# A GNN layer on one core: the ELU stage starts with the six groups that are still on chip

## Chip, cores and metric

The kernel runs on one core of one Trainium2 chip. The metric is the device time of one execution, in microseconds (us). All tensors are float32.

## What is computed

The layer has 6250 nodes and 200,000 edges, with 128 channels each. The edges are sorted by their target `dst`. What matters here:

```python
h    = relu(layernorm(x))                               # per node
z    = concat([h[src], edge_attr], axis=1) @ w1.T + b1  # per edge
e    = elu(batchnorm(z, bn1_w, bn1_b))                  # mean and variance over all 200,000 edges
s    = segment_sum(e, dst, 6250)                        # and cnt, the number of edges of each node
agg  = s / maximum(cnt, 1)
out  = concat([h, agg], axis=1) @ w2.T + b2
return x + elu(batchnorm(out, bn2_w, bn2_b))
```

The first batch norm needs statistics over all edges, so `z` of every edge must be complete before the first ELU. That splits the work into an edge stage, an ELU stage and a node stage.

## The kernel before

**Groups.** 512 edges (128 rows of 4) are a group. There are 390 full groups (`FULL`) and a tail of 320 edges, so `GROUPS` is 391. Three groups are a chunk (`H = 3`), one transfer of 768 KB; there are 130 chunks. Twelve groups (`U = 12`) are a turn of the ELU stage: 32 full turns (`TURNS`) and a short one of six groups (`SHORT`), then the tail. Two groups are a pair, the unit in which the ELU stage works; a turn has six pairs, counted q = 0 to 5.

**Edge stage.** For each group, SyncE (SP) loads the edge features, TensorE (PE) transposes them (L839), ScalarE (ACT) copies them (L1056), PE multiplies (L851) and adds the gathered rows of the node table (L871). GpSimd (POOL) issues the gathers, four for each group (L698). ACT writes `z` to the edge value buffer `z_buf` (`keep_z`, L1065), six groups deep (`EB = 6`), and VectorE (DVE) adds it to the statistics (L1269). SP stores each finished chunk to `z_dram` (`store_z`, L483). `e_buf` is the buffer of the loaded features, also six groups deep.

**ELU stage.** `zi_buf` is a name for the twelve groups of `e_buf` and `z_buf` together. SP loads the stored chunks back into it (`load_z`, L579), chunk c of a turn into groups 3c to 3c+2. Chunks 0 and 1 of the first turn fall in `e_buf`, and are loaded as soon as the last features are transposed; chunks 2 and 3 fall in `z_buf`, so SP first stores the last chunk and the tail (`store_rest`, L562), waits until all is stored, and loads then. POOL applies the batch norm (L733), PE transposes (L923), ACT takes the exponential (L1147), DVE makes the ELU (`elu`, L1377), and PE sums over the edges of a node by a product with a one-hot matrix (L934), which DVE has built (`sum_hot`, L1313). ACT copies the sums (L1155), PE turns them (L944), and DVE adds each group's window of 48 nodes to the table `agg` (`add_window`, L1392).

**What `add_window` does on DVE.** It reads the first node of the group's window from `base_row` into a register (`value_load`, L1388), waits for the turned window (L1389) and for the addition before it (L60), and works out the address in the table. In the loop over turns (`Fori`) all of these numbers are register expressions of the turn number. DVE's order for each pair is: `elu` of pair q, `add_window` of the first group of pair q-3, `sum_hot` of pair q+1, `add_window` of the second group of pair q-3.

**Counts.** During the ELU stage's first turn the edge counts are inverted: SP takes them out to DRAM and in again (L585, L587), DVE inverts them after its third `elu` (L1397 to L1401), and SP writes them out (L589). SP issues no load of the second turn before that.

**Order.** Every engine has a program of its own, written out by hand and tied to the others by semaphores. The edge stage is fully unrolled. In the ELU stage POOL is unrolled too; PE, ACT and DVE have the first turn unrolled, a loop over turns 1 to 31 (`edge_turns`, L410), and the short turn unrolled; SP has two loops. If a window could be wider than 48 nodes, another branch (`Else`) is taken; it is not with these inputs.

Of the kernel before, what the change touches and what calls it, by code (L numbers as in the profile page):

```python
# [21 lines left out]
F32 = mybir.dt.float32  # L22
# [8 lines left out]
ds = bass.ds  # L31

P = 128
# [38 lines left out]
def gnn_kernel(nc, x, src, dst, edge_attr, w1, b1, bn1_w, bn1_b, w2, b2, bn2_w, bn2_b, out):  # L72
# [95 lines left out]
    with ExitStack() as ctx:  # L168
# [81 lines left out]
        high_now = sb_over("high_now", rest_base, [P, LC], F32)  # L250
        node_hot = [node_hot_a[:, i, :] for i in range(3)] + [node_hot_b[:, i, :] for i in range(RING - 6)] + [node_hot_c[:, i, :] for i in range(3)]
# [138 lines left out]
        def count(it, s):  # L390

            return it * U + s

# [52 lines left out]
        def _(sp):  # L446
# [110 lines left out]
            store_z(CHUNKS - 2)  # L557

            def store_rest():
                store_z(CHUNKS - 1)  # L560
                z_complete(GROUPS)
                sp.dma_start(z_dram[CHUNKS, :, 0:TAIL_E], z_buf[:, 0, 0:TAIL_E]).then_inc(z_out[0], 16)  # L562

            def all_z_stored():
                sp.wait_ge(z_out[0], 16 * (CHUNKS // 2 + 1))
                sp.wait_ge(z_out[1], 16 * (CHUNKS // 2))

            def load_z(it, c):
                if isinstance(it, int) and it == 0 and c == 0:  # L570
                    sp.wait_ge(e_turned, GROUPS)
                    for landed in z_out:
                        sp.wait_ge(landed, 16 * U)
                if isinstance(it, int) and it == 0 and c == 2:
                    store_rest()
                    all_z_stored()
                    sp.wait_ge(z_counted, GROUPS)
                wait(sp, lin_ready, (it - 1) * PU + -(-(c * H + H) // 2))
                sp.dma_start(zi_buf[:, c * H:(c + 1) * H, :].rearrange("p a b -> p (a b)"),  # L579
                             z_dram[ds(it * CU + c, 1), :, :].rearrange("n p f -> (n p) f")).then_inc(z_in[c], 16)  # L580
# [13 lines left out]
            def turn_c(it, groups):  # L594
# [5 lines left out]
                if isinstance(it, int) and it == 0:  # L600
                    sp.wait_ge(cnt_added, GROUPS + 1)
                    invert_counts()

# [9 lines left out]
            with sp.If(wide < WIN):  # L613
# [9 lines left out]
                sp.wait_ge(lin_ready, (TURNS - 1) * PU + -(-(SHORT + 1) // 2))  # L623
                sp.dma_start(zi_buf[:, SHORT, 0:TAIL_E], z_dram[CHUNKS, :, 0:TAIL_E]).then_inc(z_in[SHORT // H], 16)
            with sp.Else():
# [6 lines left out]
                all_z_stored()  # L632
# [30 lines left out]
        def _(pool):  # L663
# [61 lines left out]
            def line(it, q, groups, cols):  # L725
                m = it * PU + q
                for c in sorted({2 * q // H, (2 * q + groups - 1) // H}):
                    pool.wait_ge(z_in[c], 16 * (it + 1))
# [820 lines left out]
```

## Time and profile before

| what | value |
|---|---|
| median of 3 runs | 2305.76 us (2304.03 to 2305.95) |
| the profiled execution's own time | 2302.57 us |
| its span, first to last instruction | 2300.8 us |
| mean granted TensorE clock | 0.976 |
| PE, share of the span busy | 93% |
| DVE | 84% |
| POOL | 69% |
| ACT | 55% |

The shares are averages over three stages. The edge stage lasts until about 1790 us of the span, the ELU stage from there to about 2246 us, the node stage to the end. A busy PE need not be PE at its peak.
### The profile page before, as it was taken

The page shows a single profiled execution, that of the slowest core. Times are in us where ns is not written, and L with a number is a line of the kernel's source. Part 1 is how long each engine was busy: PE and PEld are TensorE (multiplying, and loading weights), DVE is VectorE, ACT ScalarE, POOL GpSimd, SP SyncE. Part 2 cuts the span into 40 slices and gives each one's busy share as a digit, 9 for nine tenths or more (in the row PEclk, how much of TensorE's full clock was granted, in tenths as well). Part 3 has the DMA queues.
Part 4 walks back from the last instruction along what each step waited for, and adds up shares of the span by engine and source line. Part 5 has one row for each costly group of instructions (what it writes and reads, how often), then busy time and mean ns, then how long its engine had stood idle before and what let it go on. Part 6 is the DMA issues. An engine that isn't in the chain of part 4 may idle for free.

```text
span 2300.8 us, 55994 instructions
## 1 busy us (share of the span) xinstructions
PE 2137.6 (93%) x14141; PEld 1563.3 (68%) x14141; DVE 1923.2 (84%) x3707; ACT 1260.7 (55%) x1934; POOL 1595.6 (69%) x1647
## 2 busy tenths in 40 slices
PE   5799999999999999999999999999996799999996
PEld 4567666767666676667666666667664688888883
DVE  6779888988888888889888888889875688888886
ACT  5556555555555555556555555555542455555554
POOL 5777777777777777777777777777777455555543
PEclk9999999999999999999999999999997799999997
DMA  7555555655555565555555555555554677777741
GB/s 206 167 175 180 183 182 169 188 169 182 187 183 175 176 188 169 182 178 182 179 182 183 173 181 187 170 182 186 174 171 149 241 251 251 256 244 254 246 160 56
DMA packets 180264, 431.13 MB, mean 187 GB/s; under 512 B 38666, under 2 KB 67978, under 8 KB 180023
## 3 DMA queue, kind: packets, MB, share of 16 engines
q1 hardware_dynamic: 132664, 336.44, 43.0%
q0 software_dynamic: 44512, 91.15, 15.2%
q8 instruction: 79, 1.29, 0.2%
q14 instruction: 161, 1.32, 0.2%
q10 hardware_dynamic: 2848, 0.92, 0.2%
HBM read 318.71 MB, written 109.66 MB: 186 GB/s over the span
## 4 chain that ended last, share of the span: by engine, by line
POOL 56%; PE 21%; issue 19%; DMA 2%; DVE 1%; ACT 1%; DVEq 0%; POOLq 0%; SPq 0%; ACTq 0%
POOL edge_buf L698 56%; PE ps L934 8%; PE ps L923 8%; PE ps L944 2%; DMA edge_buf<-p_table,src_idx 2%; PE ps L998 1%; PE ps L999 0%; DVE edge_buf L1210 0%; PE ps L871 0%; ACT edge_buf L1195 0%; DMA w_all<-in_L_gnn_w 0%; ACT edge_buf L1197 0%; PE ps L887 0%; PE ps L886 0%; PE ps L851 0%
## 5 line engine op out<-in xcount | busy, mean ns | idle before, releaser
L698 POOL DMA_INDIRECT edge_buf<-p_table,src_idx x1391 | 1322.4, 951 | 434.2 <-issue 418.8
L1065 ACT ACTIVATE edge_buf<-ps,vecs 128x512 f32<-128x512 f32 x391 | 268.8, 688 | 721.4 <-PE ps L871 678.8
L1281 DVE TENSOR_SCALAR node_hot_a<-ps,node_id 128x512 fp32r<-128x512 f32 x571 | 406.4, 744 | 54.1 <-PE ps L887 52.8
L1281 DVE TENSOR_SCALAR node_hot_c<-ps,node_id 128x512 fp32r<-128x512 f32 x566 | 402.8, 744 | 49.8 <-PE ps L887 46.1
L851 PE MATMUL ps<-edge_buf,wT 128*128 128x512 f32 x708 | 396.1, 642 | 2.8 <-ACT edge_buf L1065 2.7
L871 PEld LDWEIGHTS ps<-ident,edge_buf 128*128 128x128 f32 x1401 | 171.1, 144 | 312.6 <-DMA edge_buf<-p_table,src_idx 186.9
L733 POOL TENSOR_SCALAR edge_buf<-edge_buf,bn_k 128x1024 f32<-128x1024 f32 x196 | 234.1, 1195 | 206.9 <-PE ps L923 193.6
L1147 ACT ACTIVATE edge_buf<-ps,minus_one 128x1024 f32<-128x1024 f32 x196 | 217.9, 1112 | 190.9 <-PE ps L923 190.9
L871 PE MATMUL ps<-ident,edge_buf 128*128 128x128 f32 x1401 | 221.4, 281 | 94.0 <-DMA edge_buf<-p_table,src_idx 93.4
L1281 DVE TENSOR_SCALAR node_hot_b<-ps,node_id 128x512 fp32r<-128x512 f32 x380 | 273.8, 744 | 37.9 <-PE ps L887 37.9
L1269 DVE BATCH_NORM_STATS2 stats<-edge_buf 128x6 f32<-128x512 f32 x384 | 262.6, 684 | 26.7 <-ACT edge_buf L1065 26.7
L886 PE MATMUL ps<-node_hot_a,p_high 128*128 128x512 f32 x681 | 282.2, 414 | 0.0
L886 PE MATMUL ps<-node_hot_c,p_high 128*128 128x512 f32 x678 | 280.0, 413 | 0.0
L887 PE MATMUL ps<-node_hot_a,p_low 128*128 128x512 f32 x681 | 270.2, 397 | 0.0
L887 PE MATMUL ps<-node_hot_c,p_low 128*128 128x512 f32 x678 | 268.2, 396 | 0.0
L1056 ACT ACTIVATE edge_buf<-ps 128x512 f32<-128x512 f32 x391 | 232.0, 594 | 50.2 <-issue 47.4
L1377 DVE SCALAR_TENSOR_TENSOR edge_buf<-edge_buf,ps 128x1024 f32<-128x1024 f32 x196 | 237.7, 1213 | 15.8 <-ACT edge_buf L1147 10.0
L839 PE MATMUL ps<-ident,edge_buf 128*128 128x128 f32 x1564 | 239.0, 276 | 0.6 <-DVE flag L1253 0.6
L923 PE MATMUL ps<-ident,edge_buf 128*128 128x128 f32 x1564 | 209.5, 278 | 10.5 <-POOL edge_buf L733 8.3
L934 PE MATMUL ps<-edge_buf,one_hot 128*64 128x128 f32 x3128 | 216.8, 281 | 0.4 <-DVE one_hot L1313 0.2
L839 PEld LDWEIGHTS ps<-ident,edge_buf 128*128 128x128 f32 x1564 | 188.4, 143 | 20.3 <-issue 18.6
L934 PEld LDWEIGHTS ps<-edge_buf,one_hot 128*64 128x64 f32 x3128 | 169.2, 138 | 33.5 <-issue 32.6
(125 smaller groups left out, 2937.5 us busy)
## 6 DMA issues: line engine op xcount, KB each, us to landing
edge_buf<-in_edge_attr SPq DMA_DIRECT2D x130, 768.0 KB
z_edges<-edge_buf SPq DMA_DIRECT2D x130, 768.0 KB
edge_buf<-z_edges SPq DMA_DIRECT2D x130, 768.0 KB, 4.3
win_rows<-p_table SPq DMA_DIRECT2D x1920, 0.5 KB
edge_buf<-p_table,src_idx POOLq DMA_INDIRECT x1391
edge_buf<-p_table ACTq DMA_DIRECT2D x1280, 0.5 KB
w_all<-in_src SPq DMA_DIRECT2D x37, 256.0 KB
p_table<-x_sb SPq DMA_DIRECT2D x7, 448.0 KB, 2.7
```

The costliest lines, as they stand in the source:

```text
L698: pool.indirect_dma_start(out=g_buf[0:rows, r % U, k * C:(k + 1) * C], out_offset=None, in_=p_dram[:, :], in_offset=bass.IndirectOffsetOnA ...
L839: last = pe.transpose(edge_bank[n % EDGE_BANKS][:, k * rows:(k + 1) * rows], e_buf[0:rows, n % EB, k * C:(k + 1) * C], ident[0:rows, 0:rows])
L851: pe.matmul(z_bank[:, 0:edges], wT[:, 1, :], t_buf[:, n % NPS, 0:edges], start=True, stop=False)
L871: last = pe.matmul(z_bank[:, k * rows:(k + 1) * rows], gathered, ident[0:rows, 0:rows], start=False, stop=(k == K - 1), is_transpose=True)
L886: pe.matmul(pick_bank[j % 2], p_high[:, a, :], node_hot[order % RING], start=(a == 0), stop=False)
L887: last = pe.matmul(pick_bank[j % 2], p_low[:, a, :], node_hot[order % RING], start=False, stop=False)
L923: last = pe.transpose(pair_bank[q % 2][0:rows, g, k * C:(k + 1) * C], f_buf[:, f + g, k * rows:(k + 1) * rows], ident[:, :])
L934: last = pe.matmul(ps[g * HALF:(g + 1) * HALF, 4, 0:C], one_hot[0:rows, q % NPS, g, k, :], m_buf[0:rows, q % NPS * 2 + g, k * C:(k + 1) * ...
L1065: act.activation(z_buf[:, n % EB, 0:edges], bank[:, 0:edges], ACT.Identity, bias=vecs[:, 5:6]).then_inc(saved, 1)
L1269: dve.bn_stats(own, z_buf[:, n % EB, 0:K * rows_of(n)]).then_inc(z_counted, 1)
L1281: dve.tensor_scalar(node_hot[order % RING], src_bank[j % 2], node_id[:, a:a + 1], None, ALU.is_equal).then_inc(node_hot_dve, 1)
L1377: dve.scalar_tensor_tensor(out=edges, in0=edges, scalar=1.0, in1=ps[0:rows, b:b + groups, :], op0=ALU.min, op1=ALU.max).then_inc(elu_ready, 1)
```

## The change

The last six full groups and the tail are not stored and not loaded again. The ELU stage takes them first, out of `z_buf` and out of a buffer of the tail's own (`late_z`). Turn 0 so begins with groups 384 to 389; the stored groups follow six places later than before: group 0 is in place 6 of turn 0. Chunk c of a turn has become chunk 4*turn + c - 2 of the store, and in turn 0 only c = 2 and 3 are loaded, into `e_buf`. On DVE, `sum_hot` and `add_window` must now read the indices of a group that isn't the running count any more (`group_of`: the count less 6), while the semaphores still count by the running count. DVE has turn 1 unrolled as well, and its loop goes over turns 2 to 31.

```diff
@@ buffers
+        late_z = sb_over("late_z", rest_base, [P, TAIL_E], F32)[:, :]
@@ which group stands in a place of the ELU stage
+        def group_of(it, s):
+            if not isinstance(it, int):
+                return it * U + s - EB
+            place = it * U + s
+            if place < EB:
+                return FULL - EB + place
+            return place - EB if place < FULL else place
@@ SP, end of the edge stage
-            store_z(CHUNKS - 2)
             def store_rest():
+                store_z(CHUNKS - 2)
                 store_z(CHUNKS - 1)
                 z_complete(GROUPS)
-                sp.dma_start(z_dram[CHUNKS, :, 0:TAIL_E], z_buf[:, 0, 0:TAIL_E]).then_inc(z_out[0], 16)
+                sp.dma_start(z_dram[CHUNKS, :, 0:TAIL_E], late_z).then_inc(z_out[0], 16)
...
@@ SP, load_z
-                if isinstance(it, int) and it == 0 and c == 0:
-                    sp.wait_ge(e_turned, GROUPS)
-                    for landed in z_out:
-                        sp.wait_ge(landed, 16 * U)
-                if isinstance(it, int) and it == 0 and c == 2:
-                    store_rest()
-                    all_z_stored()
-                    sp.wait_ge(z_counted, GROUPS)
+                if isinstance(it, int) and it == 0:
+                    if c < EB // H:
+                        return
+                    if c == EB // H:
+                        sp.wait_ge(e_turned, GROUPS)
+                        for landed in z_out:
+                            sp.wait_ge(landed, 16 * U)
                 wait(sp, lin_ready, (it - 1) * PU + -(-(c * H + H) // 2))
-                sp.dma_start(zi_buf[:, c * H:(c + 1) * H, :]...,
-                             z_dram[ds(it * CU + c, 1), :, :]...).then_inc(z_in[c], 16)
+                place = (c * H + EB) % U
+                sp.dma_start(zi_buf[:, place:place + H, :]...,
+                             z_dram[ds(it * CU + c - EB // H, 1), :, :]...).then_inc(z_in[c], 16)
@@ SP, end of turn 0
                     sp.wait_ge(cnt_added, GROUPS + 1)
                     invert_counts()
+                    z_stored(CHUNKS // 2 - 1, CHUNKS // 2 - 1)
+                    sp.wait_ge(z_counted, GROUPS)
@@ SP, after the short turn
-                sp.wait_ge(lin_ready, (TURNS - 1) * PU + -(-(SHORT + 1) // 2))
-                sp.dma_start(zi_buf[:, SHORT, 0:TAIL_E], z_dram[CHUNKS, :, 0:TAIL_E]).then_inc(z_in[SHORT // H], 16)
@@ POOL, the batch norm of a pair
-                for c in sorted({2 * q // H, (2 * q + groups - 1) // H}):
-                    pool.wait_ge(z_in[c], 16 * (it + 1))
+                for c in sorted({2 * q // H, (2 * q + groups - 1) // H}) if groups == 2 else ():
+                    wait(pool, z_in[c], 16 * (it if c < EB // H else it + 1))
...
@@ ACT, keep_z
-                if n % H == 0:
+                if n % H == 0 and n < FULL:
                     wait(act, z_out[n // H % 2], 16 * (n // EB))
...
@@ DVE, sum_hot and add_window
-                    count(it, 2 * q), groups, rows, iota_row).then_inc(hot_ready, 1)
+                    group_of(it, 2 * q), groups, rows, iota_row).then_inc(hot_ready, 1)
             def add_window(it, q, g):
                 n = count(it, 2 * q + g)
-                base = dve.value_load(base_row[0:1, ds(n, 1)], min_val=0, max_val=N - 1)
+                base = dve.value_load(base_row[0:1, ds(group_of(it, 2 * q + g), 1)], min_val=0, max_val=N - 1)
                 dve.wait_ge(win_turned, it * PU + q + 1)
                 wait(dve, win_added, n)
@@ DVE, the ELU stage
-                edge_turns(dve, turn_c)
+                for it in range(2):
+                    turn_c(it, U)
+                with dve.Fori(2, TURNS) as it:
+                    turn_c(it, U)
+                turn_c(TURNS, SHORT)
```

PE and ACT keep their programs of the ELU stage.

## Rows read from the trace of the kernel before

**Rows 1.** Longest waits in 1830 to 2200 us, by engine: us in total, times, longest.
```profile
DVE agg L1392 <- issue: 44.1, 163, 0.4
...
POOL edge_buf L733 <- PE ps L923: 172.7, 166, 1.2
...
ACT edge_buf L1147 <- PE ps L923: 153.9, 166, 1.0
```

**Rows 2.** Timeline of DVE, one turn of the loop: start, us, instruction, idle before.
```profile
1952.40 1.22 DVE L1377 SCALAR_TENSOR_TENSOR edge_buf<-edge_buf,ps 128x1024 f32<-128x1024 f32 x1 [0.19 <-issue]
...
1954.76 1.21 DVE L1377 SCALAR_TENSOR_TENSOR edge_buf<-edge_buf,ps 128x1024 f32<-128x1024 f32 x1
...
1956.84 0.20 DVE L1392 TENSOR_TENSOR agg<-agg,ps 128x48 f32 x1 [0.28 <-issue]
1956.96 1.22 DVE L1377 SCALAR_TENSOR_TENSOR edge_buf<-edge_buf,ps 128x1024 f32<-128x1024 f32 x1
...
1961.14 0.20 DVE L1392 TENSOR_TENSOR agg<-agg,ps 128x48 f32 x1 [0.20 <-issue]
...
1965.84 1.22 DVE L1377 SCALAR_TENSOR_TENSOR edge_buf<-edge_buf,ps 128x1024 f32<-128x1024 f32 x1 [0.19 <-issue]
```

**Rows 3.** Timelines of ACT and PE in the same turn.
```profile
1952.52 1.11 ACT L1147 ACTIVATE edge_buf<-ps,minus_one 128x1024 f32<-128x1024 f32 x1 [0.85 <-PE ps L923]
...
1953.77 1.06 PE L923 MATMUL ps<-ident,edge_buf 128*128 128x128 f32 x8
```

**Rows 4.** DVE's sequencer by line, 1846 to 2200 us: xcount, ns min/median/max.
```profile
L60 DVEq EVENT_SEMAPHORE  x316: 21/21/21, 1846.9 to 2199.8; - x158
...
L1389 DVEq ALU_OP  x54: 40/40/40, 1847.9 to 2199.7; - x54
...
L1313 DVEq FUSED_REGOPS  x158: 81/82/99, 1845.9 to 2197.8; - x158
```

**Rows 5.** DVE's sequencer at line L60, node stage, 2247 to 2268 us.
```profile
L60 DVEq ALU_OP  x6: 40/40/40, 2255.9 to 2266.4; - x6
```

**Rows 6.** Timeline of SP's queue where the ELU stage begins.
```profile
1774.93 0.34 SPq L483 DMA_DIRECT2D z_edges<-edge_buf  x1
...
1779.69 0.80 SPq L579 DMA_DIRECT2D edge_buf<-z_edges  x2
...
1792.17 0.82 SPq L579 DMA_DIRECT2D edge_buf<-z_edges  x2
1793.04 0.31 SPq L585 DMA_DIRECT2D counts<-agg  x1
...
1805.33 0.24 SPq L589 DMA_DIRECT2D inverse_counts<-src_idx  x1
1805.97 0.37 SPq L579 DMA_DIRECT2D edge_buf<-z_edges  x1
```

**Rows 7.** Chain that ended last, where the ELU stage begins: start us, us, what.
```profile
1779.63 6.17 DMA edge_buf<-p_table,src_idx
...
1805.33 2.56 DMA inverse_counts<-src_idx
```

**Rows 8.** Timelines of DVE, PE and POOL around the inversion of the counts.
```profile
1803.23 0.25 DVE L1397 TENSOR_SCALAR src_idx<-src_idx 31x202 f32<-31x202 f32 x1
...
1807.08 1.04 PE L923 MATMUL ps<-ident,edge_buf 128*128 128x128 f32 x8
...
1820.15 1.04 PE L923 MATMUL ps<-ident,edge_buf 128*128 128x128 f32 x8
...
1822.31 1.04 PE L923 MATMUL ps<-ident,edge_buf 128*128 128x128 f32 x8
...
1810.42 1.20 POOL L733 TENSOR_SCALAR edge_buf<-edge_buf,bn_k 128x1024 f32<-128x1024 f32 x1 [8.13 <-DMA edge_buf<-z_edges]
```

**Rows 9.** Timelines of DVE and ACT where turn 2 begins.
```profile
1831.35 1.22 DVE L1377 SCALAR_TENSOR_TENSOR edge_buf<-edge_buf,ps 128x1024 f32<-128x1024 f32 x1 [0.22 <-issue]
...
1829.93 1.11 ACT L1147 ACTIVATE edge_buf<-ps,minus_one 128x1024 f32<-128x1024 f32 x1 [0.93 <-PE ps L923]
```

More of the change, by code:

```diff
@@ L556, in _, with z_stored @@
             sp.dma_start(e_buf[0:TAIL_ROWS, 0, :], e_tail).then_inc(e_in[0], 16)
[L557 removed]
             def store_rest():
+                store_z(CHUNKS - 2)
                 store_z(CHUNKS - 1)
                 z_complete(GROUPS)
[L562 to L567 removed]
+                sp.dma_start(z_dram[CHUNKS, :, 0:TAIL_E], late_z).then_inc(z_out[0], 16)
+            def z_stored(even, odd):
+                sp.wait_ge(z_out[0], 16 * even)
+                sp.wait_ge(z_out[1], 16 * odd)
             def load_z(it, c):
[L570 to L577 removed]
+                if isinstance(it, int) and it == 0:
[5 more added lines that the diff above has]
+                            sp.wait_ge(landed, 16 * U)
                 wait(sp, lin_ready, (it - 1) * PU + -(-(c * H + H) // 2))
[L579 to L580 removed]
+                place = (c * H + EB) % U
+                sp.dma_start(zi_buf[:, place:place + H, :].rearrange("p a b -> p (a b)"),
+                             z_dram[ds(it * CU + c - EB // H, 1), :, :].rearrange("n p f -> (n p) f")).then_inc(z_in[c], 16)
             def invert_counts():
@@ L631, in _ @@
                 store_rest()
-                all_z_stored()
+                z_stored(CHUNKS // 2 + 1, CHUNKS // 2)
                 sp.wait_ge(z_counted, GROUPS)
@@ L726, in line @@
                 m = it * PU + q
-                for c in sorted({2 * q // H, (2 * q + groups - 1) // H}):
-                    pool.wait_ge(z_in[c], 16 * (it + 1))
+                for c in sorted({2 * q // H, (2 * q + groups - 1) // H}) if groups == 2 else ():
+                    wait(pool, z_in[c], 16 * (it if c < EB // H else it + 1))
                 wait(pool, lin_turned, m - NPS + 1)
             def line_now(it, q, groups, cols):
+                place = (2 * q + EB) % U
                 f = q % NPS * 2
                 pool.tensor_scalar(f_buf[:, f:f + 2, :].rearrange("p a b -> p (a b)")[:, 0:cols],
-                                   zi_buf[:, 2 * q:2 * q + 2, :].rearrange("p a b -> p (a b)")[:, 0:cols],
+                                   zi_buf[:, place:place + 2, :].rearrange("p a b -> p (a b)") if groups == 2 else late_z,
                                    bn_k[:, 1:2], bn_k[:, 4:5], ALU.mult, ALU.add).then_inc(lin_ready, 1)
@@ L1064, in keep_z @@
                 bank, saved = (pick_bank[PICKED.index(n) % 2], picked_saved) if n in PICKED else (z_bank, q_saved)
-                act.activation(z_buf[:, n % EB, 0:edges], bank[:, 0:edges], ACT.Identity, bias=vecs[:, 5:6]).then_inc(saved, 1)
+                act.activation(z_buf[:, n % EB, 0:edges] if n < FULL else late_z, bank[:, 0:edges], ACT.Identity, bias=vecs[:, 5:6]).then_inc(saved, 1)
             def spread_sources(j):
@@ L1268, in statistics @@
                     own = stats[:, n, :]
-                dve.bn_stats(own, z_buf[:, n % EB, 0:K * rows_of(n)]).then_inc(z_counted, 1)
+                dve.bn_stats(own, z_buf[:, n % EB, :] if n < FULL else late_z).then_inc(z_counted, 1)
             def match_nodes(order, j, a):
```

## Prediction, made before the result was known

> **What bounds the kernel now.** I read the page first (engine shares, forty slices, chain), then the timelines of all engines from 1740 to 1850 us, where the change is made, and then one turn of the ELU loop, because the change also edits DVE's address arithmetic, and that runs thirty times.
>
> In the loop, look at the waits first [rows 1]. POOL waits for PE (172.7 us) and ACT waits for PE (153.9 us). DVE waits for neither: it has 44.1 us of gaps in front of the addition of a window (L1392), 163 of them, and all are "<-issue". PE has no wait of note, which looks as if PE were the bound. The timeline of one turn says otherwise [rows 2, 3]. DVE's ELU of pair 1 starts at 1954.76, but the exponential that it needs ended at 1952.52 + 1.11 = 1953.63: DVE is 1.1 us late, and not for want of input. PE's next transposes (L923) start at 1953.77, which is 0.15 us after the end of DVE's ELU of pair 0 (1952.40 + 1.22 = 1953.62), whose PSUM banks they write into. So PE follows DVE. A turn of six pairs takes DVE 1965.84 - 1952.40 = 13.44 us, 2.24 us a pair, while PE without that wait does one in 2.16 us, 1820.15 to 1822.31 [rows 8], 12.96 us a turn.
>
 Two gaps show that it sets the pace: the one in front of the second window's addition is 0.28 us in pair 1 and 0.20 us in pair 4 [rows 2]. The code of the two pairs is the same but for one register addition at L1389, which a turn has in pairs 1 and 2 only (54 of them in some 26 turns) [rows 4]. It lies underneath the long ELU instruction, and still the pair is some 0.08 us longer for it. Nothing that DVE's sequencer does in this loop is hidden.
>
> At the start of the ELU stage the chain goes through something else. The last full group's gather, issued at 1779.63, is 6.17 us in landing [rows 7]. Then come the batch norm's scale, the first pairs, and from 1805.33 the inverse counts: SP puts all loads of turn 1 behind L589, so the first goes out at 1805.97 [rows 6] and POOL stands idle for 8.13 us until 1810.42 [rows 8].
>
> **The change, part by part.**
>
> *Stores and loads that go.* Gone are two chunk stores (1774.93 and the one after it), the tail's store, the two chunk loads at 1792.17 [rows 6], and the tail's load. None of them ends a wait on the path. POOL's fourth and fifth pair waited for the loads of 1792.17, but PE was behind POOL there. The load of the tail is issued long before its use. What stalls PE in turn 1 is the loads from 1805.97 on, and these stay. SP could send the counts out when they are added, some 4 us before 1793.04; but DVE inverts them at 1803.23, directly after its third ELU [rows 8], by its program's order and not by the counts' arrival. So SP comes free at 1805.33 as before. The new `z_stored` and `z_counted` waits stand in front of the load of 1805.97; all are long satisfied: at the 0.08 us that an instruction of DVE's sequencer costs (above), three are 0.24 us at most, and the second load of the turn, which is what comes late there, hangs on the inverse counts' landing and not on SP. I take +0.1.
>
> *The gathers.* The store of 1774.93 competes with the last gathers. Without it the end of the edge stage can come a little sooner. But the 6.17 us gather of [rows 7] is issued at the same moment as the two chunk loads of 1779.69 [rows 6], and these stay. Bounds: 0.5 us later (the loads, moved forward with `e_turned`, meet the gather earlier) to 3.6 us sooner (if it landed as fast as the inverse counts, 2.56 us [rows 7]). I take -0.2, near the row that stays.
>
> *The register arithmetic of DVE, thirty turns.* Before, `add_window` had one number n = 12*it + s for the read of `base_row` and for the wait on `win_added`. Now the read takes n - 6 and the wait takes n. Constants are folded into one addition, so it is two additions in place of one. Counting over a turn: of the twelve calls, three find the wait's value already in a register (12*it itself, and 12*it + 2 and + 4, which `sum_hot` now makes one pair earlier); nine need an addition of their own. It falls between the wait on `win_turned` and that on `win_added`. Up to now the first of two such waits rode on the address arithmetic and the other one was an EVENT_SEMAPHORE of 21 ns [rows 4]. Where a register operation stands between two waits, as in the node stage's loop, it carries the first one itself, as an ALU_OP of 40 ns [rows 5], and no EVENT_SEMAPHORE is left. So I expect nine times 40 - 21 = 19 ns, 171 ns a turn. Four FUSED_REGOPS change length by one operation (two longer, two shorter, 4 to 18 ns each by the spread at L1313 [rows 4]); I take -7 ns together. That is 164 ns a turn, and all of it is on the path, since DVE's sequencer is. Thirty turns: +4.9 us.
>
> Bounds of this term: if the additions hide, 0; nothing lets it fall below that. If each is an instruction more with its wait kept apart, it costs what pair 1 pays against pair 4, 0.08 us: 9 x 0.08 x 30 = +21.6 us. I stay near 5, by the rows of the node stage.
>
> The Trainium skill has a rule that speaks for the lower bound: "Perfetto Trace Analysis", section Sequencer Loop, says that the sequencer pushes engine instructions into a queue and goes on, and carries out control instructions itself; the waiting is done behind it. Read so, register work costs an engine nothing while the engine has an instruction of over a microsecond to do. By that the term would be 0 and the sum some 4.9 us lower; by [rows 2] the queue runs empty in each pair, and the work counts in full.
>
> *Turn 1 of DVE unrolled.* It has no register expressions, so DVE keeps up with PE. It did so nearly before: in turn 2 its first ELU starts at 1831.35, the exponential having ended at 1829.93 + 1.11 = 1831.04 [rows 9]. The 0.31 us of that lateness goes: -0.3. Below it the turn cannot fall, PE sets it.
>
> *Sum.* 4.9 - 0.3 - 0.2 + 0.1 = +4.5 us. The profiled execution took 2302.57 us (span 2300.8 and 1.8 around it), so one like it would take 2307.1. The median of the runs shown stands 3.2 us above that execution: 2305.76 + 4.5 = 2310.3 us.
>
> **Rivals.**
>
> *A. The additions are hidden or fused away.* For it: DVE's long ELU instruction. Against: the gaps of 0.28 and 0.20 us. Time: 2305.76 - 0.4 = 2305.4.
>
> *B. Separate instructions.* Nine ALU_OPs a turn on top of the EVENT_SEMAPHOREs. For it: the pattern of L1389 in the loop. Against: [rows 5]. Time: 2305.76 + 21.6 - 0.4 = 2327.
>
> *C, the other side: the stall in turn 1 goes.* PE needs from 1807.08 to 1820.15 for three pairs, 13.1 us in place of 3 x 2.16 = 6.5 [rows 8]. If turn 1's loads were out in time, 6.6 us would be saved: 2305.76 + 4.5 - 6.6 = 2303.7, faster than before. Place: SP's queue between 1793.04 and 1805.97. It decides from the point where the first load of turn 1 is issued 4.5 us earlier, before 1801.5. For it: the counts can go out four microseconds sooner, and 1.5 MB of loads no longer stand beside them. Against: DVE's place for the inversion, 1803.23, doesn't move, and SP waits for it. The Trainium skill would give the gathers and count transfers something here ("DMA: Bandwidth & Descriptors", section Latency and other measured facts: a lighter load on HBM makes the fixed cost of a DMA smaller); the rows have it as the 6.17 us of one gather, but what loads the queues at that moment is not what is taken out.
>
> **How the numbers follow.** Forecast 0.62, A 0.13, B 0.10, C 0.10, something unforeseen 0.05. The forecast's own range is 2308.3 to 2312.3 (1.5 to 2 us either way for the fused lengths and the gathers). The range for 8 in 10 takes in A and C: 2303.2 to 2313.5; B is left out, with half of the unforeseen. About 0.2%, 4.6 us, can be told from no change; the forecast's +4.5 stands on that edge, so half of its chance counts as slower (0.31) and half as the same. Slower: 0.31 + 0.10 (B) + 0.02 = 0.43. Faster: part of C and of the unforeseen, 0.07. Same: 0.50.
>
> **What would show it.** In the profile after: at L60, fewer DVE EVENT_SEMAPHOREs (3 of 12 a turn left) and some nine ALU_OPs of 40 ns a turn; a turn of DVE's loop at 13.60 us in place of 13.44; PE's L923 still 0.15 us behind DVE's ELU; the gap in front of the second L1392 20 ns longer in each pair. At the start: POOL's first L733 within 0.5 us of 1793.2, L589 at about 1805.3, POOL idle some 8 us up to 1810.5, and turn 2 of DVE beginning 0.3 us sooner. I am wrong if the turn stays at 13.44 (A) or comes to 14.1 or more (B), or if L589 or the first load of turn 1 moves by more than a microsecond (C).

## The result, and the profile after

The changed kernel takes 2314.78 us (median of 9 runs, 2308.48 to 2318.92), the one before 2306.26 us (9 runs beside it, 2304.03 to 2310.13). The ratio is 1.0032, 95% interval [1.002, 1.0044]: slower by some 7 us, and outside the predicted range, above its upper end. (The ratio, set on the 2305.76 us that the prediction started from, would give 2313.1, just inside that end of 2313.5.) A second set of runs of the same kernel (e1 below) gave 1.0037 [1.0023, 1.005].

Page of the changed kernel: span, busy time and the transfer queue that the stores and loads use.

```profile
span 2306.7 us, 55953 instructions
...
PE 2140.4 (93%) x14141; PEld 1560.4 (68%) x14141; DVE 1925.9 (83%) x3707; ACT 1260.2 (55%) x1934; POOL 1593.8 (69%) x1647
...
q1 hardware_dynamic: 131800, 332.97, 41.5%
```

No engine is busier than before in a way that explains 6 us of span (2306.7 against 2300.8), and less is moved, as intended. The time is not in the busy shares, so look at one turn of the ELU loop on DVE (lines are ten further down: L1377 is L1387, L1392 is L1402, L1313 is L1323, L923 is L933). The rows answer to [rows 2].

```profile
1951.28 1.22 DVE L1387 SCALAR_TENSOR_TENSOR edge_buf<-edge_buf,ps 128x1024 f32<-128x1024 f32 x1 [0.30 <-issue]
...
1955.77 0.20 DVE L1402 TENSOR_TENSOR agg<-agg,ps 128x48 f32 x1 [0.31 <-issue]
1955.89 1.21 DVE L1387 SCALAR_TENSOR_TENSOR edge_buf<-edge_buf,ps 128x1024 f32<-128x1024 f32 x1
...
1958.09 0.21 DVE L1402 TENSOR_TENSOR agg<-agg,ps 128x48 f32 x1 [0.38 <-issue]
1958.21 1.22 DVE L1387 SCALAR_TENSOR_TENSOR edge_buf<-edge_buf,ps 128x1024 f32<-128x1024 f32 x1
...
1960.22 0.21 DVE L1402 TENSOR_TENSOR agg<-agg,ps 128x48 f32 x1 [0.21 <-issue]
...
1965.08 1.22 DVE L1387 SCALAR_TENSOR_TENSOR edge_buf<-edge_buf,ps 128x1024 f32<-128x1024 f32 x1 [0.30 <-issue]
```

A turn is 1965.08 - 1951.28 = 13.80 us, before it was 13.44 in [rows 2]. Thirty of them are the loss: from the first ELU of turn 2 to that of the last, short turn it is 414.0 us against 403.2. Two places carry most of it. The gap in front of the turn's first ELU is 0.30 in place of 0.19 us, and the pair from 1955.89 to 1958.21 takes 2.32 us, where before it took 2.18 (from 1956.96 in [rows 2] to the ELU below). The other pairs are longer by a few hundredths only.

```profile
1959.14 1.21 DVE L1377 SCALAR_TENSOR_TENSOR edge_buf<-edge_buf,ps 128x1024 f32<-128x1024 f32 x1
```

DVE's sequencer at line L60 in the changed kernel, 1846 to 2200 us (xcount, ns min/median/max), answers to [rows 4]:

```profile
L60 DVEq ALU_OP  x255: 40/40/40, 1846.4 to 2199.0; - x128
L60 DVEq EVENT_SEMAPHORE  x78: 21/21/21, 1848.5 to 2197.8; - x78
L60 DVEq FUSED_REGOPS  x26: 64/64/64, 1853.0 to 2197.9; - x26
```

In the 25.7 turns of that stretch these are three EVENT_SEMAPHOREs of 21 ns a turn, where there were twelve, and ten ALU_OPs of 40 ns, where there was one (the row of before stands below): nine were swapped, as foretold. That is the predicted part of the loss. The two long gaps are not.

```profile
L60 DVEq ALU_OP  x26: 40/40/40, 1859.3 to 2195.5; - x26
```

Where the ELU stage begins: SP's queue, answering to [rows 6].

```profile
1778.73 0.80 SPq L588 DMA_DIRECT2D edge_buf<-z_edges  x2
1785.27 0.28 SPq L594 DMA_DIRECT2D counts<-agg  x1
...
1801.72 0.23 SPq L598 DMA_DIRECT2D inverse_counts<-src_idx  x1
1802.50 0.37 SPq L588 DMA_DIRECT2D edge_buf<-z_edges  x1
```

Timelines of DVE and of POOL in the same stretch, answering to [rows 8]:

```profile
1787.65 0.49 DVE L1279 BATCH_NORM_STATS2 late_stats<-late_z 128x6 f32<-128x320 f32 x1 [2.40 <-ACT late_z L1075]
...
1794.87 1.22 DVE L1387 SCALAR_TENSOR_TENSOR edge_buf<-edge_buf,ps 128x1024 f32<-128x1024 f32 x1 [2.93 <-ACT edge_buf L1157]
...
1799.62 0.25 DVE L1407 TENSOR_SCALAR src_idx<-src_idx 31x202 f32<-31x202 f32 x1
```

```profile
1807.14 1.20 POOL L743 TENSOR_SCALAR edge_buf<-edge_buf,bn_k 128x1024 f32<-128x1024 f32 x1 [8.47 <-DMA edge_buf<-z_edges]
```

The counts leave SP at 1785.27, 7.8 us sooner than before. But DVE still inverts them directly after its third ELU (1799.62), SP sends the inverse at 1801.72, and the loads of turn 1 wait behind it. POOL is idle for 8.47 us, before 8.13. What did move is the stage's begin: the first ELU is at 1794.87, before at 1797.60.

The first execution's 5.9 us of span add up so: -2.7 up to the first ELU, +0.3 in turn 0, -2.3 in turn 1, +10.8 in the thirty turns behind, -0.2 from there on.

### The profile page after: what moved, and what is told of

It reads as the page before. It is cut to its first block, busy times and chain, and to the rows that moved or that the text cites. A ratio compares the mean times of both kernels' runs of the same rounds, so it can differ in the third digit from the quotient of the medians.

```text
span 2306.7 us, 55953 instructions
## 1 busy us (share of the span) xinstructions
PE 2140.4 (93%) x14141; PEld 1560.4 (68%) x14141; DVE 1925.9 (83%) x3707; ACT 1260.2 (55%) x1934; POOL 1593.8 (69%) x1647
## 4 chain that ended last, share of the span: by engine, by line
POOL 55%; PE 22%; issue 18%; DMA 2%; DVE 2%; ACT 1%; DVEq 0%; POOLq 0%; SPq 0%; ACTq 0%
POOL edge_buf L707 53%; PE ps L933 8%; PE ps L944 7%; PE ps L954 2%; POOL edge_buf L743 2%; PE ps L896 1%; PE ps L897 1%; DMA edge_buf<-p_table,src_idx 1%; PE ps L861 1%; PE ps L881 1%; PE ps L1008 0%; PE ps L1009 0%; PE ps L849 0%; DVE edge_buf L1220 0%; DVEq L1398 0%
## 5 line engine op out<-in xcount | busy, mean ns | idle before, releaser
L881 PEld LDWEIGHTS ps<-ident,edge_buf 128*128 128x128 f32 x1401 | 170.2, 143 | 312.6 <-DMA edge_buf<-p_table,src_idx 189.7
L1387 DVE SCALAR_TENSOR_TENSOR edge_buf<-edge_buf,ps 128x1024 f32<-128x1024 f32 x196 | 237.7, 1213 | 19.2 <-ACT edge_buf L1157 10.5
L933 PE MATMUL ps<-ident,edge_buf 128*128 128x128 f32 x1564 | 208.3, 277 | 17.6 <-POOL edge_buf L743 14.3
L849 PEld LDWEIGHTS ps<-ident,edge_buf 128*128 128x128 f32 x1564 | 189.3, 144 | 20.3 <-issue 17.9
L933 PEld LDWEIGHTS ps<-ident,edge_buf 128*128 128x128 f32 x1564 | 173.0, 142 | 33.5 <-POOL edge_buf L743 18.3
```

Source lines behind the costliest of these rows:

```text
L849: last = pe.transpose(edge_bank[n % EDGE_BANKS][:, k * rows:(k + 1) * rows], e_buf[0:rows, n % EB, k * C:(k + 1) * C], ident[0:rows, 0:rows])
L881: last = pe.matmul(z_bank[:, k * rows:(k + 1) * rows], gathered, ident[0:rows, 0:rows], start=False, stop=(k == K - 1), is_transpose=True)
L933: last = pe.transpose(pair_bank[q % 2][0:rows, g, k * C:(k + 1) * C], f_buf[:, f + g, k * rows:(k + 1) * rows], ident[:, :])
```

## The experiments

"The loop's place" is the number of its first and last instruction in DVE's program, counted in the compiled kernel. The loop has 115 instructions in both kernels. It stands at 4928 to 5042 before and at 5012 to 5126 after, since turn 1, written out ahead of it, is 84 instructions. "Turn" is the steady turn of DVE's loop, read as above.

**e1. The changed kernel once more.** No edit.

> The changed kernel once more, for a second profile. Theory: the change costs DVE's loop 0.352 us a turn (13.80 in place of 13.45 us), and gives back 2.7 us at the end of the edge stage (the last gathers no longer meet a store) and about 2 us in turn 1. Then the loop shows 13.80 again, the first ELU of DVE stands 2 to 3 us earlier than in the kernel before (1797.6), and the ratio is 1.002 to 1.004. Rival: what was given back was the luck of one execution; then the first ELU is within 1 us of 1797.6, or turn 1 is near 17 us again, and the ratio is nearer 1.004 to 1.005.

2312.48 us (5 runs), ratio 1.0037 [1.0023, 1.005]; turn 13.80 us. The first ELU came at 1796.47 here, and turn 1 took 16.57 us in place of 14.97. So the loop is the same in both executions, and what lies ahead of it is not: turn 1's gain in the first profile can't be put down to the change.

**e2. The additions alone, in the kernel before.**

```diff
...
+            def read_at(it, s, rest=()):
+                if isinstance(it, int):
+                    return (count(it, s), *rest, 0)
+                return (count(it, s) - EB, *rest, EB)
-                    count(it, 2 * q), groups, rows, iota_row).then_inc(hot_ready, 1)
+                    *read_at(it, 2 * q, (groups, rows, iota_row))).then_inc(hot_ready, 1)
-                base = dve.value_load(base_row[0:1, ds(n, 1)], min_val=0, max_val=N - 1)
+                at, first = read_at(it, 2 * q + g)
+                base = dve.value_load(base_row[0:1, first:BLK * P][:, ds(at, 1)], min_val=0, max_val=N - 1)
```

> The kernel before, with nothing of the change but DVE's second register number: in the loop the reads of rel_dst and base_row take the count less 6 out of a view that begins 6 groups later, the waits take the count. Loop over turns 1 to 31, in the same place of DVE's program. Theory: each of nine EVENT_SEMAPHOREs a turn becomes an ALU_OP that carries the wait; a turn is 13.60 to 13.62 us (before 13.45), +5 us in all, ratio 1.002. Rival (the whole 0.352 us a turn is this arithmetic): a turn is 13.80 us, +11 us, ratio 1.0047.

2306.24 us (11 runs), ratio 1.0004 [0.9995, 1.0013]; turn 13.50 us. DVE's sequencer at L60 in the same stretch says why it moved so little:

```profile
L60 DVEq EVENT_SEMAPHORE  x315: 21/21/21, 1846.3 to 2199.7; - x158
L60 DVEq ALU_OP  x27: 40/40/40, 1846.5 to 2197.6; - x27
```

The "- 6" of the read was taken out again by the slice that begins 6 further on, before it became an instruction. The waits are still EVENT_SEMAPHOREs. What little changed agrees with the turn: by their recorded durations the register operations of a turn are 57 ns longer together than before, and the turn is 0.06 us longer. The experiment did not make what it was to measure; e4 and e5 do.

**e3. The unrolled turn alone, in the kernel before.**

```diff
-                edge_turns(dve, turn_c)
+                for it in range(2):
+                    turn_c(it, U)
+                with dve.Fori(2, TURNS) as it:
+                    turn_c(it, U)
+                turn_c(TURNS, SHORT)
```

> The kernel before, with nothing of the change but DVE's turn 1 unrolled: the loop over turns 2 to 31 stands 84 instructions later in DVE's program and is otherwise unchanged. Theory: the loop now lies across a boundary of the instruction memory, which costs DVE's sequencer 0.1 us where it runs over it (in pair 2) and 0.1 us where the branch jumps back over it; a turn is 13.64 us, +5.5 us in all, ratio 1.0024. Rival (place does not matter, the arithmetic is all): a turn is 13.45 us, ratio 1.000.

2311.58 us (8 runs), ratio 1.0032 [1.0021, 1.0043]. One turn on DVE:

```profile
1953.25 1.22 DVE L1377 SCALAR_TENSOR_TENSOR edge_buf<-edge_buf,ps 128x1024 f32<-128x1024 f32 x1 [0.30 <-issue]
...
1960.02 0.20 DVE L1392 TENSOR_TENSOR agg<-agg,ps 128x48 f32 x1 [0.38 <-issue]
...
1966.95 1.22 DVE L1377 SCALAR_TENSOR_TENSOR edge_buf<-edge_buf,ps 128x1024 f32<-128x1024 f32 x1 [0.30 <-issue]
```

The loop's code is the old one, word for word, and yet a turn is longer by 0.2 us (13.70 here, 13.67 in the mean), with both long gaps where the changed kernel has them. What differs is the loop's place, or that something ran ahead of it.

**e4. The changed kernel with rotated index tables.** `rel_dst` and `base_row` are laid out in the order of use (the last six full groups first), so `n` reads both and DVE's loop from turn 1 on is that of the kernel before, in its place.

```diff
...
-                    group_of(it, 2 * q), groups, rows, iota_row).then_inc(hot_ready, 1)
+                    count(it, 2 * q), groups, rows, iota_row).then_inc(hot_ready, 1)
-                base = dve.value_load(base_row[0:1, ds(group_of(it, 2 * q + g), 1)], min_val=0, max_val=N - 1)
+                base = dve.value_load(base_row[0:1, ds(n, 1)], min_val=0, max_val=N - 1)
...
+                edge_turns(dve, turn_c)
```

> The changed kernel with the index tables rel_dst and base_row laid out in the order of the ELU stage (group 384 to 389 in places 0 to 5), so that DVE's reads take the count itself, as before, and its loop goes over turns 1 to 31 again in the old place. Theory: a turn is 13.45 us again; what is left is the gain at the end of the edge stage and in turn 1, 2 to 5 us: ratio 0.998 to 0.999. Rival (that gain was luck): ratio 1.000. If the change's loss lies in SP's or POOL's new order: ratio over 1.002 still.

2301.95 us (11 runs), ratio 0.9989 [0.998, 0.9998]; turn 13.45 us. Keeping the groups on chip is worth some 2.5 us (0.5 to 4.6 by the interval) when it doesn't touch DVE's loop.

**e5. The changed kernel, its loop moved by 44 instructions.**

```diff
+                if 100 <= n < 144:
+                    dve.engine_nop()
```

> The changed kernel, with 44 instructions that do nothing added to VectorE's program in the edge stage (one in each of the steps 100 to 143, where VectorE has idle time). Nothing of the ELU stage is changed but the place of its loop in VectorE's program: instructions 5012 to 5126 become 5056 to 5170. Theory 'place': the two extra gaps of 0.1 us in each turn come where VectorE's program crosses a fixed boundary near instruction 5053, once on the way and once on the jump back. The loop then lies wholly behind it, a turn falls from 13.80 to 13.60 us (13.45 of before and the register additions alone), and 30 turns take 6 us off: 2312.5 becomes 2306.5 (2304 to 2309). Rival 'work': the gaps belong to the new code itself (the additions, the unrolled turn ahead of the loop). A turn stays at 13.80 us and the time at 2312.5. Prediction's own claim (0.164 us a turn for the additions): 13.61.

2305.92 us (11 runs), ratio 1.0006 [0.9997, 1.0016]. One turn:

```profile
1954.08 1.22 DVE L1389 SCALAR_TENSOR_TENSOR edge_buf<-edge_buf,ps 128x1024 f32<-128x1024 f32 x1 [0.19 <-issue]
...
1960.78 0.21 DVE L1404 TENSOR_TENSOR agg<-agg,ps 128x48 f32 x1 [0.29 <-issue]
...
1967.66 1.22 DVE L1389 SCALAR_TENSOR_TENSOR edge_buf<-edge_buf,ps 128x1024 f32<-128x1024 f32 x1 [0.19 <-issue]
```

Forty-four instructions that do nothing, in another stage, make the kernel 7 us faster than e1: 13.58 us a turn, both long gaps gone. The theory of the place holds and its rival is out. What is left over the 13.45 us of e4 is the additions, 0.13 us a turn; the prediction had 0.16.

**e6. Chunk 128 stored in the edge stage again.** In the changed kernel:

```diff
+            store_z(CHUNKS - 2)
             def store_rest():
-                store_z(CHUNKS - 2)
...
-                    z_stored(CHUNKS // 2 - 1, CHUNKS // 2 - 1)
+                    z_stored(CHUNKS // 2, CHUNKS // 2 - 1)
```

> The changed kernel, but the store of the second to last chunk of z stays in the edge stage, as before, and is not moved behind its end. Theory 'store': the first ELU came 1.1 to 2.7 us earlier in the changed kernel (1794.9 and 1796.5 against 1797.6, 1799.2 and 1798.0) because this store no longer shares the DMA engines with the last gathers. It comes back to about 1797.5 to 1798, and the time rises by 1 to 2 us to 2314. Rival 'loads': what shared them were the loads of z for turn 0, which stay gone here: the first ELU stays at 1794.9 to 1796.5 and the time at 2312.5. The loop turn is 13.80 us by both.

2312.68 us (5 runs), ratio 1.0045 [1.0031, 1.006]. That doesn't tell the two apart, and the first ELU's absolute time doesn't either, since the whole edge stage ends earlier or later by 1.5 us between executions. A better measure is from DVE's statistics of group 386 to the first ELU; in the kernel before:

```profile
1774.93 0.70 DVE L1269 BATCH_NORM_STATS2 late_stats<-edge_buf 128x6 f32<-128x512 f32 x1 [0.98 <-ACT edge_buf L1065]
...
1797.60 1.22 DVE L1377 SCALAR_TENSOR_TENSOR edge_buf<-edge_buf,ps 128x1024 f32<-128x1024 f32 x1 [2.93 <-ACT edge_buf L1147]
```

That is 22.67 us. In the first profiles of all kernels that end the stage as before (before, e2, e3, e10, e11, e12) it is 22.45 to 22.76 and once 23.64, 22.8 in the mean; in the six that end it as changed (after, e1, e4, e5, e7, e8) 20.48 to 21.16, 20.8 in the mean. So the gain there is 2.0 us, and e6 has 20.93 (timeline of DVE, e6):

```profile
1775.84 0.69 DVE L1280 BATCH_NORM_STATS2 late_stats<-edge_buf 128x6 f32<-128x512 f32 x1 [1.02 <-ACT edge_buf L1076]
...
1796.77 1.22 DVE L1388 SCALAR_TENSOR_TENSOR edge_buf<-edge_buf,ps 128x1024 f32<-128x1024 f32 x1 [2.93 <-ACT edge_buf L1158]
```

The store of chunk 128 has no part in it. The rival named the loads of turn 0. Both kernels issue the same two loads beside the last gathers (1779.69 before, 1778.73 after), and the two that are gone were issued behind them, at 1792.17. The large transfer that is left is the last chunk's store; e9 tries it, with those two loads still gone.

**e9. Both last chunks stored, though nobody reads them.** In addition to e6's edit:

```diff
                 if isinstance(it, int) and it == 0:
+                    store_z(CHUNKS - 1)
                     sp.wait_ge(cnt_added, GROUPS + 1)
...
+                    z_stored(CHUNKS // 2, CHUNKS // 2)
```

> The changed kernel with both last full chunks of z (128 and 129) stored as before, though nobody reads them: chunk 129's store stands behind turn 0's first two loads, as before. In the kernels before, the first ELU came 22.7 us behind VectorE's statistics of group 386 (22.67, 22.76, 22.69), in the changed ones 20.5 to 21.2, and with chunk 128's store alone 20.9. Theory 'last store': the last chunk's store, which goes out at about 1784 us beside the last gathers, is what held them (a gather took 5.9 us with it, 3.4 to 4.0 without). The 22.7 us come back, the tail's gather takes 5 to 6 us, and the time rises by 1.8 us over the changed kernel's, to 2314 (ratio 1.0046). Rival 'the tail's own buffer': it was the tail's wait for a place in the ring of six, or something else in the order of work; 20.9 us stay and the time stays at 2312.5 (ratio 1.0038).

From the statistics of group 386 (1774.71) to the first ELU (1797.58) it is 22.87 us: the full delay is back. The chain that ended last has the tail's gather in each of these four (start, us, what): first e3, which has the store, then e9, e6 and the changed kernel.

```profile
1783.44 5.91 DMA edge_buf<-p_table,src_idx
```

```profile
1784.06 4.85 DMA edge_buf<-p_table,src_idx
```

```profile
1784.11 3.99 DMA edge_buf<-p_table,src_idx
```

```profile
1783.04 3.18 DMA edge_buf<-p_table,src_idx
```

SP issues the store at 1783.67 in e3 and at 1785.89 in e9. The gather takes 5.4 to 6.2 us in the five profiles of kernels that end the stage as before in which the chain goes through it, 3.1 to 4.0 us in the seven changed ones without that store. In e9 it is 4.85 us, less than the 5 to 6 expected: its length makes up 1.3 of the 2.0 us. The other 0.7 is that this gather was issued late, 9.35 us behind the statistics of group 386 (elsewhere 7.8 to 8.9), which a store issued after it can't have done. Nor is the store the only thing that can lengthen it. Turn 0's two loads were issued 2.4 us ahead of the gather in e9, 3.2 to 4.3 us ahead in the other seven, where the gather takes 3.8 to 4.0 us when they are 3.2 to 3.7 us ahead and 3.1 to 3.6 when they are 4.0 to 4.3. What speaks for the store is the comparison at one distance: with the loads 3.6 to 3.7 us ahead it is 5.4 to 6.2 us in e2, e10 and e12, which have the store, and 3.8 and 4.0 in e5 and e6, which don't. And in the profile of before the same 22.67 us came with that store behind the gathers: there the last full group's gather took the 6.17 us of [rows 7], for a reason that no run shows. So the store is the likely cause of the larger part, and not shown alone.

The time is 2315.7 us (5 runs), ratio 1.0041 [1.0027, 1.0054]. The interval holds both expectations (1.0038 and 1.0046) and can't tell them apart.

**e7. The inversion of the counts behind the first pair.** In the changed kernel:

```diff
-                    if isinstance(it, int) and it == 0 and q == 2:
+                    if isinstance(it, int) and it == 0 and q == 0:
```

> The changed kernel, but VectorE inverts the counts behind the first pair of turn 0, not behind the third. Theory 'order': SyncE's queue holds the loads of turn 1 behind the store of the inverted counts (it leaves at 1801.7 us, the first load at 1802.5), and so GpSimd waits 8.5 us. The inversion comes some 3.5 us earlier (two pairs), the loads too, and turn 0 shrinks by 3 to 3.5 us: 2312.5 becomes 2309 to 2309.5. Rival 'stores': the loads are held by the landing of the last stores of z, or the time is lost again at the next wait; no change, 2312.5. The loop turn is 13.80 us by both.

2308.32 us (8 runs), ratio 1.0024 [1.0013, 1.0034]: 3 us below e1's 1.0037, as expected, though the two intervals overlap; the profile is the stronger witness. SP's queue, with the first ELU at 1795.58:

```profile
1799.62 0.23 SPq L598 DMA_DIRECT2D inverse_counts<-src_idx  x1
1800.41 0.37 SPq L588 DMA_DIRECT2D edge_buf<-z_edges  x1
```

and POOL:

```profile
1804.82 1.20 POOL L743 TENSOR_SCALAR edge_buf<-edge_buf,bn_k 128x1024 f32<-128x1024 f32 x1 [5.43 <-DMA edge_buf<-z_edges]
```

The first load goes out 4.8 us behind the first ELU (7.6 in the changed kernel), POOL's idle time falls from 8.47 to 5.43 us, and turn 0 from 16.85 (16.16 in e1) to 14.57. The stall was where the prediction had it, tied to DVE's place for the inversion.

**e10 and e11. The kernel before, its loop moved by 84 and by 340 instructions.** No turn unrolled, no addition.

```diff
+                if 100 <= n < 184:      # e11: 40 <= n < 380
+                    dve.engine_nop()
```

> The kernel before, with 84 instructions that do nothing added to VectorE's program in the edge stage (one in each of the steps 100 to 183), so that its loop stands at 5012 to 5126, where the changed kernel has it; no turn is unrolled and no addition made. Theory 'place': the crossing near instruction 5053 alone costs 0.2 us a turn: 13.66 us a turn against 13.45, and 6.5 us on the time (ratio 1.0028). Rival: an unrolled turn ahead of the loop was what did it (as in the kernel that only unrolled turn 1); the turn stays at 13.45 us and the time at that of before.

> The same with 340 such instructions (one in each of the steps 40 to 379): the loop stands at 5268 to 5382, which is the changed kernel's place plus 256 instructions (16 KiB of 64 bytes each). Theory: boundaries come every 256 instructions, so that this loop crosses the next one at the same spot inside it: again 13.66 us a turn, ratio 1.0028. Rival: the boundary near 5053 is one of a coarser grid (512 or more) or stands alone: 13.45 us a turn and ratio 1.000. The 340 instructions themselves lie in the edge stage, where VectorE has idle time; if they cost there, the stage's end comes later and the loop turn still tells.

e10: 2312.34 us (6 runs), ratio 1.0033 [1.0021, 1.0046]. e11: 2311.58 us (7 runs), ratio 1.0031 [1.002, 1.0042]. One turn of each:

```profile
1957.97 1.22 DVE L1379 SCALAR_TENSOR_TENSOR edge_buf<-edge_buf,ps 128x1024 f32<-128x1024 f32 x1 [0.30 <-issue]
...
1964.71 0.20 DVE L1394 TENSOR_TENSOR agg<-agg,ps 128x48 f32 x1 [0.37 <-issue]
...
1971.64 1.22 DVE L1379 SCALAR_TENSOR_TENSOR edge_buf<-edge_buf,ps 128x1024 f32<-128x1024 f32 x1 [0.30 <-issue]
```

```profile
1956.90 1.22 DVE L1379 SCALAR_TENSOR_TENSOR edge_buf<-edge_buf,ps 128x1024 f32<-128x1024 f32 x1 [0.29 <-issue]
...
1963.64 0.20 DVE L1394 TENSOR_TENSOR agg<-agg,ps 128x48 f32 x1 [0.36 <-issue]
...
1970.56 1.22 DVE L1379 SCALAR_TENSOR_TENSOR edge_buf<-edge_buf,ps 128x1024 f32<-128x1024 f32 x1 [0.30 <-issue]
```

13.67 and 13.66 us a turn, gaps in the same two spots. The place alone does it, and 256 instructions further on it does the same. With e5 (5056 to 5170: nothing) and the kernel before (4928 to 5042: nothing), a boundary lies between instructions 5042 and 5056. The starts of DVE's instructions in the traces put it in front of 5053: in e3 and e10 the step from the loop's 41st instruction to its 42nd is 0.11 us longer than before, in e11 too, where that is 5309.

That does not make 256 the spacing, since a loop of 115 fits between two boundaries 128 apart as well. The short turn behind the loop decides it. Timelines of DVE there, first e5, then e3:

```profile
2246.28 0.21 DVE L1404 TENSOR_TENSOR agg<-agg,ps 128x48 f32 x1 [0.61 <-PE ps L954]
```

```profile
2247.25 0.20 DVE L1392 TENSOR_TENSOR agg<-agg,ps 128x48 f32 x1 [0.99 <-PE ps L944]
```

The gap of 0.99 us stands at instruction 5181 of e3. In e5 that number is reached earlier in the same code, ten instructions behind the loop, and there the pair takes 2.19 us (2239.07 to 2241.26) where e3 has 1.83. The kernel before has such a step at 5053, e11 at 5437, and the nine kernels with the bounds check and without idle instructions have one at 4925, in turn 0, 0.36 us or more above the same step in the three with idle instructions. So a boundary stands every 128 instructions, and code that runs once over it loses 0.35 to 0.38 us where nothing hides it, against 0.1 us for each crossing in the loop.

**e12. The bounds check left out, in the kernel before.** Every read of a window's first node into a register is followed by two register operations that check its bounds.

```diff
-                base = dve.value_load(base_row[0:1, ds(n, 1)], min_val=0, max_val=N - 1)
+                _, (base,) = nc.values_load_multi_w_load_instructions(
+                    base_row[0:1, ds(n, 1)], engines=(mybir.EngineType.DVE,), min_val=0, max_val=N - 1,
+                    skip_runtime_bounds_check_because="the first node of a window is below N")
```

> The kernel before, but the bounds check of VectorE's read of each window's first node is left out; the loop has 91 instructions instead of 115 and stands at 4916 to 5006, without a crossing. Theory: VectorE's sequencer, not its busy time, sets the pace of the ELU loop, and this alone brings the turn from 13.45 to 12.94 us, which the kernel with all edits showed: 15.3 us in 30 turns, 2290 us (ratio 0.9932). Rival: the turn of 12.94 us needed the order of turn 0 or the values kept on chip too (their buffers come free at other times); the turn stays above 13.2 us.

2286.72 us (5 runs), ratio 0.9921 [0.9906, 0.9935]; turn 12.94 us. The waits of its loop (1830 to 2200 us: total, times, longest):

```profile
POOL edge_buf L733 <- PE ps L923: 165.4, 172, 1.0
ACT edge_buf L1147 <- PE ps L923: 145.4, 172, 0.9
DVE edge_buf L1377 <- ACT edge_buf L1147: 39.9, 172, 0.3
```

In [rows 1] DVE's gaps ended by "issue"; here they end with ACT's exponential, 172 times. DVE waits for input now, PE is busy in all of the 370 us, and its transposes come every 2.16 us, the figure read from turn 1 in [rows 8]. With 24 instructions fewer the loop stands at 4916 to 5006 and, against the expectation, does cross a boundary, 4925: the step there is 0.19 us, 0.09 in the kernel before. Since DVE waits for input in every pair, its turn doesn't show it.

**e8. All of it: e4, e7 and e12 together.**

> The changed kernel with its index tables rotated (no register additions, loop in the old place), the counts inverted behind the first pair of turn 0, and the bounds check of VectorE's read of each window's first node left out (two register operations of some 190 ns with their gaps, 11 times in a turn). Theory 'VectorE's sequencer sets the pace of the ELU loop': its turn loses up to 2 us on that sequencer, so that TensorE or ScalarE is next: a turn of about 12.96 us against 13.45, 15 us in 30 turns, and 3 us at the stage's start: 2302 becomes 2284 (2280 to 2292). Rival 'TensorE or another engine sets it': a turn stays at 13.45 us and only the 3 us at the start come: 2299.

2280.78 us (4 runs), ratio 0.9903 [0.9887, 0.9918], the fastest of all; turn 12.94 us. (Twelve reads a turn have the check, not eleven as the expectation says: 24 of the 115 instructions are gone.) It beats e12 by 0.0018, 4 us, where e4 and e7 would give 5.5; with four and five runs the two intervals overlap.

## Why the prediction was wrong

| term | predicted | by the turns and profiles | by the ratios |
|---|---|---|---|
| additions in DVE's loop | +4.9 us | 30 x (13.58 - 13.45) = +3.9 | e5 - e4: 0.0017, +3.9 |
| the loop's new place | none | 30 x (13.80 - 13.58) = +6.6 | e1 - e5: 0.0031, +7.1 |
| end of the edge stage | -0.2 | 20.8 - 22.8 = -2.0 | e4: -0.0011, -2.5 |
| turn 1 unrolled | -0.3 | given back in turn 2 | |
| new waits on SP | +0.1 | not measured alone | |
| sum | +4.5 | +8.5 | e1: 0.0037, +8.5 |

The last column adds up by its making; the one before it is the independent sum.

**What bounds the loop: right.** "Nothing that DVE's sequencer does in this loop is hidden" was shown from both sides, by e12 (register work away: 13.44 to 12.94) and by e5 against e4. Rivals A and B fell with it.

**The additions: right in kind, a quarter too large.** The swap of EVENT_SEMAPHORE against ALU_OP came as foretold. The fused operations came out better than the 7 ns put down for them: all of a turn together are 27 ns shorter. At L1323 three of a turn fell from 82, 82 and 81 ns to 75, 64 and 75, and one rose from 81 to 99.

**"Turn 1 of DVE unrolled ... -0.3": the step that failed.** It looked at what the unrolled turn saves and not at what it moves; the loop's new place stood in the sum at nothing, without a reason. The 84 instructions push the loop across a boundary in DVE's program. Each turn then crosses it twice, forward in pair 2 and back with the jump at its end, at 0.1 us each. In a loop whose pace is DVE's sequencer that is on the path thirty times: 6.6 us, more than every other term. The turn of 13.80 us lies between the 13.60 of the forecast and the 14.1 of rival B: no rival had it. The -0.3 didn't come either, as DVE's lateness builds up again in turn 2 (14.16 us in place of 13.80, and 14.01 against 13.67 in e3).

The Trainium skill has this in "Runtime: NRT & Kernel Launch", section Instruction fetch mechanics: instructions are fetched in blocks of 256, and "the cost of crossing a 16 KiB boundary is one DMA tail-bump, mostly hidden". This case's traces differ in both. The boundaries here come every 128 instructions (4925, 5053, 5181), of which 256 is a multiple, so that e11 alone seemed to agree. And the cost is not hidden in this loop: 13.67 against 13.45 us a turn. It is hidden in e12, where DVE waits for its input. That the cost is one of fetching instructions is a reading that the page suggests; no run shows it.

**"Stores and loads that go ... None of them ends a wait on the path": half wrong.** The gain at the end of the edge stage was undersized by 1.8 us. The prediction looked at the store of 1774.93, which has no effect (e6), and passed over "the one after it", the likely cause (e9), which goes out at 1782.6 to 1784.2 us beside the tail's gather in the five other profiles of kernels that have it in its old place. In the profile of before it stands at 1787.72, behind the gathers, because there the last full group's gather was itself late. One execution misled. The bound from the rows (3.6 us) held it.

**Rival C: right that it doesn't happen, and for the reason given.** The signs set for it ("L589 or the first load of turn 1 moves by more than a microsecond") did occur, since both came 3.5 us earlier; but 2.7 of that is the stage's earlier begin, and the rest the pace of the first three pairs (4.75 us from the first ELU to the inversion, before 5.63), not the order. A time measured from the span's start was the wrong sign. e7 has the mechanism alone: 3 us, from an edit of one digit.

What stays open: turn 1 takes 13.4 to 19.2 us in these profiles. Where the bounds check is in, it is 14.2 to 18.9 us in the kernels with the new order and 15.3 to 19.2 in those with the old one, too mixed to tell. It goes with TensorE's granted clock, as two stretches of 1797 to 1830 us show, the changed kernel and e9 (PEclk is the third figure from the end):

```profile
1797.00:1830.00 33.00, 28.38 (x308) 23.45 (x308) 24.71 (x48) 16.03 (x25) 14.38 (x13) 0.95 0.70 248
```

```profile
1797.00:1830.00 33.00, 27.85 (x244) 22.72 (x244) 21.76 (x40) 13.97 (x21) 12.82 (x11) 0.76 0.61 205
```

0.95 goes with a turn 1 of 14.97 us, 0.76 with 18.57. The four profiles with more than 18 us have 0.73 to 0.83. Whether the lower clock makes the turn long, or the stalls of a long turn lower the clock, was not tried. A spread of this size may be why single times of one kernel lie 4 us and more apart; that is not shown.

## What to carry to other kernels

Where a loop's gaps end by "issue", count every instruction of that engine's program, and also where the loop stands in it: code added or unrolled ahead of such a loop can cost more than it saves, and a few idle instructions can give it back. Take first what the sequencer does for nothing (a bounds check was worth 15 us in the loop and 18 by the ratio, the whole change 2.5). And to size a transfer that goes away, find which gather it runs beside in more than one execution.

## What the runs showed of the hardware

- DVE's program has a boundary every 128 instructions. A loop paced by DVE's sequencer pays 0.1 us for each crossing, forward as well as by the jump back (turn 13.45 to 13.67 us: e3, e10, e11), and none when it lies between two boundaries (e5, the kernel before). Code that crosses one for the first time pays 0.35 to 0.38 us (the short turn of e3 and e5). Where DVE waits for input the crossing shows in no turn (e12).
- The two register operations of a bounds check, 12 times in a turn, held DVE's turn at 13.44 us; without them it is bound by PE at 12.94.
- A wait that stands between register operations costs DVE's sequencer 40 ns as an ALU_OP in place of 21 ns as an EVENT_SEMAPHORE, in all 0.13 us for a turn with nine of them.
- The tail's gather took 5.4 to 6.2 us with a chunk store beside it (five profiles) and 3.1 to 4.0 without (seven); in e9, with the store put back, 4.85, with two loads nearer to it as well.
